# Two RWKV blocks: the last five pair chunks move between the turns of the recurrence

**Trace summary.** The page is one execution under the profiler, slowest core; times in us unless marked ns, Lnnn a source line. Parts: engine busy times, 40 slices in busy tenths (PEclk is TensorE's granted clock), DMA queues, the critical chain, the costliest instruction groups (busy, mean ns, idle before and its releaser), DMA issues.

```text
span 1158.9 us, 13936 instructions
## 1 busy us (share of the span) xinstructions
PE 1025.8 (89%) x5232; PEld 712.0 (61%) x5232; DVE 688.2 (59%) x1135; ACT 306.8 (26%) x470; POOL 297.5 (26%) x196
## 2 busy tenths in 40 slices
PE   4977899998999799998999899998999989997747
PEld 2763586646775387745776377754877458764624
DVE  3248644856557863868458744667538685478440
ACT  1132104421233114322134212422143310541111
POOL 0334210542014420433114410234204241143000
PEclk9788699988999899998999879996999989999868
DMA  9100000000000003100012100000000000000000
GB/s 362 42 0 1 1 1 1 1 0 0 0 0 0 1 1 105 73 1 1 1 37 73 36 1 1 1 1 18 0 0 0 18 1 1 1 1 19 1 1 18
DMA packets 4768, 23.74 MB, mean 20 GB/s; under 512 B 560, under 2 KB 1200, under 8 KB 2544
## 3 DMA queue, kind: packets, MB, share of 16 engines
q1 hardware_dynamic: 4720, 23.08, 5.4%
HBM read 20.98 MB, written 2.10 MB: 20 GB/s over the span
## 4 chain that ended last, share of the span: by engine, by line
PE 59%; DVE 26%; issue 12%; ACT 2%; DVEq 0%; DMA 0%; POOLq 0%; POOL 0%; SPq 0%
PE PT L485 10%; PE PO L494 8%; PE EX L595 6%; PE PM L534 5%; PE EX L579 5%; PE PM L494 4%; PE PO L614 4%; DVE KB L867 3%; PE PM L485 3%; DVE QB L885 3%; PE PT L558 3%; DVE RD L894 2%; DVE MX L818 2%; DVE MX L840 2%; DVE RB L865 2%
## 5 line engine op out<-in xcount | busy, mean ns | idle before, releaser
L949 DVE TENSOR_TENSOR ST<-EX,CONST 128x512 f32<-128x512 f32 x128 | 83.0, 685 | 102.2 <-PE EX L595 101.9
L242 POOL TENSOR_TENSOR MX<-MX,XA 128x1024 f32<-128x1024 f32 x40 | 86.9, 2174 | 206.7 <-DVE MX L840 206.7
L270 POOL TENSOR_TENSOR PR<-RB,KB 128x512 f32<-128x512 f32 x80 | 110.2, 1391 | 113.7 <-DVE WT L869 63.0
L579 PE MATMUL EX<-PR,CONST 128*128 128x512 f32 x160 | 94.7, 688 | 39.0 <-DVE QB L885 25.8
L885 DVE TENSOR_TENSOR QB<-EX,VB 128x512 f32<-128x512 f32 x112 | 76.9, 687 | 63.4 <-PE EX L579 61.0
L264 POOL TENSOR_TENSOR PR<-RB,KB 128x512 f32<-128x512 f32 x16 | 23.3, 1474 | 306.2 <-ACT RB L354 306.2
L840 DVE SCALAR_TENSOR_TENSOR MX<-PM,VEC,SX 128x256 f32<-128x256 f32 x160 | 68.2, 478 | 48.9 <-PE PM L534 46.4
L579 PEld LDWEIGHTS EX<-PR,CONST 128*128 128x128 f32 x160 | 29.7, 211 | 77.9 <-issue 44.2
L534 PE MATMUL PM<-TH,MAA 32*128 32x256 f32 x256 | 73.3, 431 | 1.6 <-ACT THB L329 0.7
L894 DVE TENSOR_REDUCE RD<-QB 128x64 f32<-128x512 f32 (+2 forms) x104 | 71.3, 686 | 3.6
L614 PE MATMUL PO<-ST,RB 128*32 128x128 f32 (+1 forms) x896 | 69.8, 284 | 1.1 <-DVE ST L949 1.1
(11 more groups left out here) (116 smaller groups left out, 1723.7 us busy)
## 6 DMA issues: line engine op xcount, KB each, us to landing
Wk<-squares SPq DMA_DIRECT2D x2, 1024.0 KB, 7.6
Wv<-squares SPq DMA_DIRECT2D x2, 1024.0 KB, 7.4
Wr<-squares SPq DMA_DIRECT2D x2, 1024.0 KB, 8.5
Wg<-squares SPq DMA_DIRECT2D x2, 1024.0 KB, 9.5
Wo<-squares SPq DMA_DIRECT2D x2, 1024.0 KB, 11.8
Wfk<-squares SPq DMA_DIRECT2D x2, 1024.0 KB, 12.5
Wfr<-squares SPq DMA_DIRECT2D x2, 1024.0 KB, 13.3
Wfv<-squares SPq DMA_DIRECT2D x2, 1024.0 KB, 14.2
```

What stands on the lines that cost most here:

```text
L242: nc.gpsimd.tensor_tensor(mx[:, :, :, :], mx[:, :, :, :], XA[:, :, :, 1:T + 1], ALU.add).then_inc(s["mixed"], 1)
L270: nc.gpsimd.tensor_tensor(o[:, :].rearrange("p (k t s) -> p k t s", t=h, s=h), r.unsqueeze(3).broadcast_to(shape), k.unsqueeze(2).broadcas ...
L579: last = nc.tensor.matmul(EX[c % 2][:, :], HEAD, PR[BUFFER[c]][:, :], start=True, stop=True)
L949: nc.vector.tensor_tensor(ST[t % NST][:, :, :], EX[(NCH + t) % 2][:, :].rearrange("p (c j) -> p c j", c=C // 2), hmask, ALU.mult).then_inc ...
```

**Old kernel.**

| | before |
|---|---|
| median of three executions | 1156.2 us (1156.09 to 1157.65) |
| the profiled execution | 1160.73 us, span 1158.9 us |
| TensorE (PE) busy | 1025.8 us, 89% |
| VectorE (DVE) busy | 688.2 us, 59% |
| ScalarE (ACT) busy / GpSimd (POOL) busy | 306.8 us, 26% / 297.5 us, 26% |
| chain that ended last | PE 59%, DVE 26%, issue 12%, ACT 2% |
| multiply of a chunk by v, L885 | 112 of mean 687 ns |
| reduction of a chunk, L894 | 104 of mean 686 ns |
| mask of a turn, L949 | 128 of mean 685 ns |
| granted TensorE clock, mean | 0.92 |

**Computes.**

```python
def step(s, rkvw):
    r_t, k_t, v_t, w_t = rkvw
    a = k_t[..., :, None] * v_t[..., None, :]
    out = jnp.einsum('bhi,bhij->bhj', r_t, u * a + s)
    s = a + w_t[..., :, None] * s
    return (s, out)
_, out = jax.lax.scan(step, s0, rkvw)
og = group_norm(out) * gn_w + gn_b
x1 = x + og * g @ Wo.T
xc = _ln(x1, ln2_w, ln2_b)
return x1 + sigmoid(xr2 @ Wfr.T) * (square(relu(xk2 @ Wfk.T)) @ Wfv.T)
```

**Modification.** The last five of the 17 chunks (12 to 16, all of level 3) are no longer summed and used ahead of the turns. Two of them come after the first pair of turns, two after the third and one after the fifth. Their sums wait for the masks of that pair, and the next pair's matmuls wait for their use. The scalings of levels 4, 5 and 6, between which some of these chunks lay, now follow one another. Two mixes of the next tile change place among the products and uses. Turn t uses buffer EX[t % 2].

```diff
--- before.py
+++ after.py
@@ -143,15 +143,15 @@
         FIRST_TURN = [[u[0] for u in TURNS].index(i) for i in ORDER]
         AHEAD = 12
 
-        MIX_AFTER_PRODUCT = [12, 15]
+        MIX_AFTER_PRODUCT = [14, 17]
         MIX_AFTER_SUM = [10, 12]
-        MIX_AFTER_USE = [9, 11]
+        MIX_AFTER_USE = [9, 12]
 
         MIX_AFTER_TURN = {1: F_V, 5: F_R, 9: F_G}
         DECAY_AFTER_TURN = 3
         KEY_AFTER_TURN = {10: 0, 11: 1, 13: 2}
-        NEXT_K_AT = 13
-        SCALE4_AT = 12
+        LATE = 12
+        LATE_AFTER_PAIR = {0: (12, 14), 2: (14, 16), 4: (16, 17)}
         EARLY = CH_END[2]
         KT_AFTER_TURN = {1: 1, 5: 2, 9: 3}
 
@@ -564,11 +564,14 @@
                 for h in range(2):
                     transposes(VB, h, s["vt_ready"])
 
-            def sum_pairs(n, lo, hi):
+            def sum_pairs(n, lo, hi, after=None):
                 for c in range(lo, hi):
                     i = CHUNKS[c][0]
                     pe.wait_ge(s["product_ready"], n * NCH + c + 1)
-                    if c >= 2:
+                    if after is not None:
+
+                        pe.wait_ge(s["kv_masked"], n * NTURN + 2 * after + c % 2 + 1)
+                    elif c >= 2:
 
                         pe.wait_ge(s["pairs_used"], n * NCH + c - 1)
                     if i < 0:
@@ -585,14 +588,17 @@
                 for d in range(2):
                     i, q, h = TURNS[t + d]
                     rows.append((0, P) if i == LEVELS else (2 * (1 << i) * q, max(1 << i, DM)))
-                    if t >= 2:
-
-                        pe.wait_ge(s["kv_masked"], n * NTURN + t + d - 1)
+                late = LATE_AFTER_PAIR.get(t // 2 - 1, (0, LATE if t < 2 else 0))[1]
+                if late:
+                    pe.wait_ge(s["pairs_used"], n * NCH + late)
+                if t >= 2:
+
+                    pe.wait_ge(s["kv_masked"], n * NTURN + t)
                 for j in range(C // 2):
                     for d, (lo, wide) in enumerate(rows):
                         i, q, h = TURNS[t + d]
                         c = h * (C // 2) + j
-                        last = nc.tensor.matmul(EX[(NCH + t + d) % 2][:, j * P:(j + 1) * P], kt_rows(ORDER.index(i), c)[lo:lo + wide, :],
+                        last = nc.tensor.matmul(EX[d][:, j * P:(j + 1) * P], kt_rows(ORDER.index(i), c)[lo:lo + wide, :],
                                                 VT[lo:lo + wide, c, :], start=True, stop=True)
                         if j == C // 2 - 1:
                             last.then_inc(s["kv_ready_1" if d else "kv_ready_0"], 1)
@@ -626,14 +632,12 @@
                     at = upto
                     if nxt:
                         mix(m, f)
-                sum_pairs(n, at, NEXT_K_AT)
 
                 for h in range(2):
                     pe.wait_ge(s["scaled"], n * LEVELS + 4)
                     pe.wait_ge(s["halves_copied"], n * 2 * LEVELS + 8)
                     pe.wait_ge(s["vt_copied"], n * 2 + h + 1)
                     transposes(KB[4 % 3], h, s["kt_ready"])
-                sum_pairs(n, NEXT_K_AT, NCH)
 
                 pe.wait_ge(s["tiles_done"], n + 1)
                 pe.wait_ge(s["scaled"], (n + 1) * LEVELS)
@@ -643,9 +647,6 @@
                                             start=(c % (C // 2) == 0), stop=False, skip_group_check=True)
                 last.then_inc(s["carry_used"], 1)
                 for t in range(NTURN):
-                    if t < 2:
-
-                        pe.wait_ge(s["pairs_used"], (n + 1) * NCH - 1 + t)
                     j = ORDER.index(TURNS[t][0])
                     if t - FIRST_TURN[j] < 2:
                         pe.wait_ge(s["kt_copied"], n * 2 * len(ORDER) + 2 * j + t - FIRST_TURN[j] + 1)
@@ -666,6 +667,8 @@
                     if nxt and t in KEY_AFTER_TURN:
                         pe.wait_ge(s["kt_copied"], (n + 1) * 2 * len(ORDER))
                         project(m, ln, F_K, "Wk", PT, "k_ready", (KEY_AFTER_TURN[t],))
+                    if t % 2 and t // 2 in LATE_AFTER_PAIR:
+                        sum_pairs(n, *LATE_AFTER_PAIR[t // 2], after=t // 2)
                 apply_pair(n, NTURN - 2)
 
 
@@ -931,13 +934,8 @@
                     at = upto
                     if nxt:
                         scale_mix(m, ln, f)
-                use_pairs(n, at, SCALE4_AT)
-                scale_level(n, 4)
-                use_pairs(n, SCALE4_AT, NCH - 3)
-                scale_level(n, 5)
-                use_pairs(n, NCH - 3, NCH - 2)
-                scale_level(n, 6)
-                use_pairs(n, NCH - 2, NCH)
+                for i in range(PAIR_LEVELS, LEVELS):
+                    scale_level(n, i)
                 dve.wait_ge(s["tiles_done"], n + 1)
 
                 hmask = HEAD.unsqueeze(1).broadcast_to([P, C // 2, P])
@@ -946,7 +944,7 @@
                     if t >= NST:
 
                         dve.wait_ge(s["applied_1" if t % 2 else "applied_0"], n * NAPPLY + APPLIED[t - NST])
-                    nc.vector.tensor_tensor(ST[t % NST][:, :, :], EX[(NCH + t) % 2][:, :].rearrange("p (c j) -> p c j", c=C // 2), hmask, ALU.mult).then_inc(s["kv_masked"], 1)
+                    nc.vector.tensor_tensor(ST[t % NST][:, :, :], EX[t % 2][:, :].rearrange("p (c j) -> p c j", c=C // 2), hmask, ALU.mult).then_inc(s["kv_masked"], 1)
                     if i == LEVELS:
 
                         rows = STATE[:, h * (C // 2):(h + 1) * (C // 2), :]
@@ -963,6 +961,8 @@
                             dve.wait_ge(s["state_done"], n + l + 2)
                     if nxt and t in MIX_AFTER_TURN:
                         scale_mix(m, ln, MIX_AFTER_TURN[t])
+                    if t % 2 and t // 2 in LATE_AFTER_PAIR:
+                        use_pairs(n, *LATE_AFTER_PAIR[t // 2])
 
                 dve.wait_ge(s["wkv_summed"], n + 1)
                 heads = [P, C * (P // HS), HS]
```

**Outcome.** Slower: a run takes 4.1% more time than it did.

The changed kernel takes 1201.7 us (median of four, 1195.6 to 1212.1) against 1156.1 us before (1155.0 to 1157.7): 45.6 us more, a ratio of 1.0408 with a 95% interval of 1.0362 to 1.0453. (The ratios in this text are not the quotients of the two medians; they differ from these by up to 0.3%.) The profiled execution took 1204.38 us, with a span of 1202.5 us. It ran at a mean granted clock of 0.902 (0.920 before). The quickest of the four ran at 0.916, almost the clock of before, and still took 1195.6 us.

A forecast was written before the change was run, and what follows sets the result against it. VectorE was taken to bound the stretch ahead of the turns, TensorE everything from the first turn on. 1156.2 us plus 26 (3.2 a tile, costs together with gain) plus 4 for the clock gave about 1186 us, range 1160 to 1206.

The forecast's parts named there:

- The cost in the turns: Between pairs of turns, the next pair waits for VectorE's chunk work: plus 4.1, 3.4 and 0.9 us after pairs one, three, five.
- The gain ahead of the turns: Before the first turn, VectorE is relieved of moved chunks, so the first pair's matmuls start 5.2 us earlier in each tile.
- The three chunks: Three moved chunks lay in front of the state matmuls; taking them away was to free 4.1 us of VectorE.
- the wait of about 0.4 us for the copies: Ahead of the turns, about 0.5 us of the gain was to go to a wait for ScalarE's copies of level 5.
- level 4 should lose about 1.6 us more as fewer products remain beside it: Ahead of the turns, level 4 shared its time with GpSimd and was to get about 1.6 us shorter.
- The clock: TensorE idles about 6 us before the state matmuls, so these and the first turns run at low clock: 0.5 us a tile.
- The way to the other side: If waits for VectorE vanish and the clock stays high, 4.3 us of matmuls stand against 5.2 us gained: 1149 us.
- The rival that fell: TensorE's low clock behind the longer idle stretch ahead of the state matmuls makes the loss; no chance given.

**Why the prediction was right, and in which terms it was off.**

The forecast was slower, 1186 us with a range of 1160 to 1206. The kernel took 1201.7 us against 1156.1, inside the range and nearly 16 us above its middle.

**The main cause.** Five pair chunks were moved from the stretch that VectorE bounds into the turns of the recurrence, which TensorE bounds. There their sums stood behind the mix, at the end of what TensorE had to do in a turn, and VectorE scaled that mix before it used them. So nothing covered VectorE's multiply, reduce and multiply before the next pair could use the buffers. With the same sums put ahead of the apply and the mix on TensorE, their uses ahead of the mix's scaling on VectorE, and nothing else changed, the kernel took 1161.8 us, 1.0029 times the kernel before (1.0010 to 1.0048): 40 of the 45.6 us hang on this order. Of the 40.7 us between the two profiled spans, 31.4 came back between the first turn and the last, and 9.6 outside the turns, where four stretches of the same work had a granted clock of 0.98 in place of 0.94. The wait for VectorE's work on the chunks is about half of the loss: with the sums kept and its work on them cut to 8 columns the kernel took 1179.5 us.

**The cost in the turns, forecast as 8.4 us a tile, 67.2 in all: right.** The forecast had VectorE scale the mix, then multiply, reduce and multiply two chunks, and only then the next pair. So the trace shows it, and measured were 67.6 us. The pieces hold in the tile that was read. The second pair's apply came 8.63 us behind the first pair, against 4.18 before, plus 4.5 where 4.1 was forecast. After the third pair it was 9.47 against 5.92, plus 3.6 where 3.4 was forecast. From the fifth to the sixth pair it was 8.53 against 7.67, plus 0.9 as forecast. Part of the agreement of the sums is luck. In two tiles the turns had already run partly at the low clock before (39.8 us, mean granted clock 0.85) and grew by only 3.7 us. The last tile has no next tile's mixes and projections between its pairs, and there they grew from 28.7 to 44.3 us, with a mean granted clock of 0.71. The forecast took eight equal tiles.

**The gain ahead of the turns, forecast as 5.2 us a tile, 41.6 in all: too large.** Measured were 36.1 us. The three chunks did free their time, and the wait of about 0.4 us for the copies was there. The term that failed is "level 4 should lose about 1.6 us more as fewer products remain beside it", 12.8 us over eight tiles. Level 4 fell by 1.05 us in three tiles, the one read among them (4.41 to 3.36 us), by 0.2 to 0.4 in four, not at all in the last, and by 4.4 us in all; the rest of the stretch gave 31.7 us where 28.8 were forecast. Before, the tail of an addition of a mix and two products of GpSimd ran beside level 4:

```profile
522.41 2.17 POOL L242 TENSOR_TENSOR MX<-MX,XA 128x1024 f32<-128x1024 f32 x1
...
524.54 1.51 POOL L270 TENSOR_TENSOR PR<-RB,KB 128x512 f32<-128x512 f32 x1
525.05 1.55 DVE L867 TENSOR_TENSOR KB<-KB,WT 128x512 f32<-128x512 f32 x1
```

The change took the two products away, but a whole addition of a mix (2.54 us) now fell there, and one product of VectorE, 0.69 us when alone, took 2.66 us beside it. The Trainium skill, page "SBUF — State Buffer", section "Who interferes with whom", says that the shared port pair is an exclusive lock and that the order of issue decides who blocks. The trace agrees: the addition had started 0.44 us earlier, and the product ended 0.56 us after it.

**The clock, forecast as 0.5 us a tile with 0 to 4 possible: too small.** The state matmuls to the first pair took 29.0 us over eight tiles against 23.6, at the low level of 1.2 GHz (3.5 to 3.7 us) in every tile, where four tiles had been at the full clock (2.2 us) before. The rest of the span, which the forecast had put at nothing, took 6.7 us more. Together that is 12 us where 4 were forecast, though not all of the 6.7 is shown to be the clock. This and the gain make 5.5 + 8 = 13.5 us, which is nearly the distance between the 30 us forecast and the 43.6 us by which the profiled span grew.

**The way to the other side, waits hidden behind other work, a high clock and 1149 us.** It did not happen in this order of work. Nearly all of its first half did once the sums stood ahead of the mix: TensorE's wait for the chunks in front of the pairs fell from 25.4 to 3.9 us. Even then the kernel only reached 1161.8 us, and 1158.0 us with five added matmuls a tile that kept TensorE busy ahead of the state matmuls (ratio 0.9992, 0.9968 to 1.0016). The forecast set 4.3 us of sums a tile against 5.2 us gained, 34.4 against 41.6 in all; measured in the kernel with the earlier sums were 36.2 us more in the turns against 36.1 us less for levels 4 to 6. The added sums cost what the emptied stretch gave.

**The rival that fell.** Low clock behind idle time is a part of the loss and not the main one. In seven of the eight tiles the turns, where the loss is, ran at a granted clock of 1.00 in the changed kernel. With five matmuls a tile added ahead of the state matmuls and the sums left late, the mean clock was 0.921 against 0.920 before, and the kernel still took 1196.9 us. With the five chunks left out altogether and the idle stretch kept it took 1140.8 us.

Some things stay open: why the better order also raised the clock in four stretches outside the turns, and what the late sums cost apart from the wait for VectorE. With levels 4 to 6 scaled in a row and all chunks ahead of the turns the kernel took 1167.1 us, 0.9% more than before. How much of that belongs to the scaling, to the place of the last three chunks behind the state matmuls or to the two moved mixes is open as well.

**What to carry to other kernels.**

Work that is moved into a stretch bounded by another engine costs there its own time and, where nothing covers it, the round trip. Look at what stands between the handing over and the need for the result: the same sums cost 45.6 us at the end of TensorE's turn and 5 us some 3 us earlier, with the mix and the apply behind them. Price such a move tile by tile; the last tile, with nothing of a next one to fill its waits, lost 15.6 us in the turns where the others lost 3.7 to 9.0.

**What the runs showed of the hardware.**

The mix and the pair of turns behind it are two groups of matmuls with 32 rows each, on other rows at least in part. They alternated in the records where they were neighbours in the program, in the kernel before (the mix at 540.08 and 540.29, the pair at 540.08 and 540.30) and in the kernel with the earlier sums. In the changed kernel, with 128-row sums between them, they ran one after the other. In the kernel with the earlier sums the pair's first matmul started at 548.32 while matmuls of the mix still started at 548.53. The Trainium skill, page "TensorEngine Tiling (Array Packing)", section "Key Properties", says that different tiles can load weights and multiply in parallel; the trace agrees, and from the third pair to the apply behind the fourth it took 1.75 us less with this overlap and without the wait of 1.37 us. What the overlap is worth alone no run shows; the difference of the two, some 0.4 us, is an estimate.

Keeping TensorE busy in one place did not keep the clock up in the next. With the added matmuls and the late sums the turns of one tile took 52.9 us in place of 43.5, and all eight 360.1 in place of 347.5. With the added matmuls and the early sums, where the turns have no waits of 1.4 us, the turns stayed at 316.3 us, but the rest of the span grew by 3.8 us, at a lower granted clock in five of its stretches.
